# Four pairs of landing places for the edge sums, and the one-hots' transfers on ScalarE's queue

**Profile.** One profiled execution on the slowest core, in us unless ns is written; L12 is line 12 of the kernel. 1 busy time (PEld: TensorE's weight loads), 2 busy tenths in 40 slices (PEclk: granted clock), 3 DMA queues, 4 the chain that ended last, 5 costly groups with the idle time before them and its releaser, 6 DMA issues. The chain is left out here.

```text
span 9971.1 us, 134288 instructions
## 1 busy us (share of the span) xinstructions
PE 5012.1 (50%) x26043; PEld 4108.4 (41%) x26044; DVE 6783.1 (68%) x15119; ACT 2745.2 (28%) x6155; POOL 5008.1 (50%) x5134
## 2 busy tenths in 40 slices
PE   0110145555657888464655554354444364444455
PEld 0110124444626667364234444353444354444444
DVE  9969946666745666675236666777777777777767
ACT  5412225555721222242111111231111142111133
POOL 0037767777766777200027776005777502777700
PEclk9555556666656676698885666795555597555578
DMA  0002222222246777382985555362344274444446
GB/s 13 0 17 50 50 52 51 51 51 51 51 43 196 206 204 205 92 249 67 253 232 154 156 155 138 120 209 76 99 100 100 70 232 132 100 103 101 103 146 193
DMA packets 1108547, 1163.93 MB, mean 117 GB/s; under 512 B 134742, under 2 KB 865663, under 8 KB 1108467
## 3 DMA queue, kind: packets, MB, share of 16 engines
q1 hardware_dynamic: 787779, 670.12, 22.3%
q0 software_dynamic: 187936, 413.32, 18.7%
q10 hardware_dynamic: 132752, 79.71, 2.7%
HBM read 775.30 MB, written 387.30 MB: 117 GB/s over the span
## 5 line engine op out<-in xcount | busy, mean ns | idle before, releaser
L1108 PE MATMUL psum<-sb_qt,sb_fw 128*128 x6688 | 1713.3, 431 | 1782.4 <-DVE sb_xt L994 1757.9
L999 POOL DMA_INDIRECT sb_xt<-scr_tab_xl,sb_xt x1664 | 1658.9, 997 | 1618.8 <-DVE sb_xt L994 1136.1
L1108 PEld LDWEIGHTS psum<-sb_qt,sb_fw 128*128 128x128 f32 x6688 | 1458.4, 306 | 2015.7 <-issue 2015.7
L1157 ACT ACTIVATE sb_fw<-psum 128x512 f32<-128x512 bf16 x840 | 501.4, 597 | 3748.2 <-PE psum L1102 3748.2
L999 POOL DMA_INDIRECT sb_xt<-scr_tab_dst,sb_xt x880 | 844.4, 960 | 284.4 <-issue 261.1
L999 POOL DMA_INDIRECT sb_xt<-scr_tab_kv,sb_xt x832 | 811.2, 975 | 285.3 <-issue 228.2
L999 POOL DMA_INDIRECT sb_xt<-scr_tab_msg,sb_xt x832 | 802.1, 964 | 299.7 <-issue 225.7
L593 POOL DMA_INDIRECT sb_la<-in_edge_attr,sb_kept x672 | 705.0, 1049 | 284.3 <-issue 219.5
L986 DVE TENSOR_TENSOR sb_fw<-sb_iota,sb_dl 128x512 bf16<-128x512 bf16 x840 | 582.7, 694 | 79.1 <-issue 49.4
L1078 DVE TENSOR_TENSOR sb_fw<-sb_xt,psum 128x512 f32<-128x512 f32 x416 | 285.4, 686 | 458.2 <-DMA sb_xt<-scr_tab_xl,sb_xt 456.0
L485 PE MATMUL psum<-sb_ident,sb_tt 128*128 128x128 f32 x448 | 108.5, 423 | 960.1 <-DVE sb_tt L455 789.9
(11 more groups left out here) (412 smaller groups left out, 11194.7 us busy)
## 6 DMA issues: line engine op xcount, KB each, us to landing
sb_xt<-scr_spill SPq DMA_DIRECT2D x832, 256.0 KB, 3.7
scr_spill<-sb_xt SPq DMA_DIRECT2D x624, 256.0 KB, 2.4
sb_tt<-scr_hot SPq DMA_DIRECT2D x832, 128.0 KB, 3.6
scr_spill<-sb_tt SPq DMA_DIRECT2D x208, 256.0 KB, 2.7
scr_tab_msg<-sb_fw SPq DMA_DIRECT2D x50, 1024.0 KB, 9.3
scr_tab_msg<-sb_fw ACTq DMA_DIRECT2D x25, 2048.0 KB, 13.3
scr_attr<-sb_la SPq DMA_DIRECT2D x208, 128.0 KB, 1.8
sb_xt<-scr_attr ACTq DMA_DIRECT2D x208, 128.0 KB
```

Source lines behind the costliest of these rows:

```text
L999: pool.indirect_dma_start(out=ring[:, j, :], out_offset=None, in_=table, in_offset=bass.IndirectOffsetOnAxis(ap=idx[:, j:j + 1], axis=0))\
L1108: m = pe.matmul(qps(b)[:, j, 0:qw], OHT[:, b, j, :], qt[:, bass.ds(tiles[j], 1), :].rearrange("p a q -> p (a q)"), start=True, stop=True)
L1157: act.activation(OHT[:, b, :, :], turned(b), ACT.Copy).then_inc(s_ohc.sem, 1)
```

**Starting point.**

| what | value |
|---|---|
| median of 3 runs | 9996.98 us (9988.94 to 10003.8) |
| profiled execution, its time | 9972.85 us |
| its span | 9971.1 us |
| PE busy | 5012.1 us (50%) |
| DVE (VectorE) busy | 6783.1 us (68%) |
| ACT (ScalarE) busy | 2745.2 us (28%) |
| POOL (GpSimd) busy | 5008.1 us (50%) |
| DMA | 1163.93 MB, mean 117 GB/s |
| L1443 matmuls (four calls of `aggregate`) | 451.8 us and 446.7 us busy, 3328 each |
| L1372 and L1376, the build | 624 and 208 instructions, median 692 ns |

**Task.**

```python
# layer 1 (8 heads)
agg = jax.ops.segment_sum(alpha[..., None] * v_j, dst, num_segments=n)
# layer 2 (one weight for an edge)
msg = proj[src, edge_type] * attn_mean[:, None]
out = jax.ops.segment_sum(msg, dst, num_segments=n_nodes) + bias
# layer 3, twice (4 heads)
out = jax.ops.segment_sum(alpha[:, :, None] * xl[src], dst, num_segments=n_nodes)
```

**Modification.** The landing places of vectors and one-hots become four pairs instead of two, one for each step of a turn; the second half lies in the buffer `KEPT`. The two transfers of one table for a step (one for each group) become one transfer of twice the size. SyncE issues only the vectors', for the same step of the next turn, when VectorE has built from them. ScalarE itself issues the one-hots' behind its two conversions of the step, after it has waited for their completion. Each consumer waits once for a step and no longer for each group.

```diff
-        VIN = over(XT, 0, [T, U, D])
+        VINS = over(XT, 0, [T, U, D]), over(KEPT, 0, [T, U, D])
-        OHB = over(TT, NT * (D + HD) + T * U * P, [T, U, P], BF16)
+        OHBS = over(TT, NT * (D + HD) + T * U * P, [T, U, P], BF16), over(KEPT, T * U * D, [T, U, P], BF16)
...
-            landed = 32
+            landed = 16
+            places = lambda arrays, k: arrays[k // 2][:, 2 * (k % 2):2 * (k % 2) + 2, :, :]
...
                         for e in range(2):
                             n, g = slot(k, e), m * 2 + e
-                            dve.wait_ge(s_land[n].sem, m * landed + (16 * (k // 2) + 16))
+                            if e == 0:
+                                dve.wait_ge(s_land[k].sem, m * landed + landed)
...
-                                t.inc(dve.tensor_tensor(MSG[:, n, :, 0:D], VIN[:, n, :, :],
+                                t.inc(dve.tensor_tensor(MSG[:, n, :, 0:D], places(VINS, k)[:, e, :, :],
...
                 def _(act):
-                    with act.Fori(0, M) as m:
+                    def load(m, k):
+                        act.dma_start(places(OHBS, k), d_hot[bass.ds(m * 2, 2), :, k * U:(k + 1) * U, :].rearrange("g p c d -> p g c d"))\
+                           .then_inc(s_hot[k].sem, 16)
+
+                    def turn_of(m, last):
                         for k in range(T):
                             act.wait_ge(s_sum.sem, m * T + (k - 1 + T))
                             for e in range(2):
...
-                                act.wait_ge(s_hot[n].sem, m * landed + (16 * (k // 2) + 16))
-                                act.activation(hot(nth), OHB[:, n, :, :], ACT.Copy).then_inc(s_oh.sem, 1)
+                                if e == 0:
+                                    act.wait_ge(s_hot[k].sem, m * landed + landed)
+                                act.activation(hot(nth), places(OHBS, k)[:, e, :, :], ACT.Copy).then_inc(s_oh.sem, 1)
+                            if not last:
+                                act.wait_ge(s_oh.sem, m * (2 * T) + (2 * k + 2))
+                                act.sem_inc(s_gate2.sem, 1)
+                                load(m + 1, k)
+
+                    for k in range(T):
+                        load(0, k)
+                    with act.Fori(0, M - 1) as m:
+                        turn_of(m, False)
+                    turn_of(M - 1, True)
...
                 def _(sp):
                     def load(m, k):
-                        for e in range(2):
-                            sp.dma_start(VIN[:, slot(k, e), :, :], d_spill[bass.ds(m * 2 + e, 1), :, k * U:(k + 1) * U, :]
-                                         .rearrange("g p c d -> (g p) c d")).then_inc(s_land[slot(k, e)].sem, 16)
-                            sp.dma_start(OHB[:, slot(k, e), :, :], d_hot[bass.ds(m * 2 + e, 1), :, k * U:(k + 1) * U, :]
-                                         .rearrange("g p c d -> (g p) c d")).then_inc(s_hot[slot(k, e)].sem, 16)
-
-                    def turn_of(m, last):
+                        pair = lambda table: table[bass.ds(m * 2, 2), :, k * U:(k + 1) * U, :].rearrange("g p c d -> p g c d")
+                        sp.dma_start(places(VINS, k), pair(d_spill)).then_inc(s_land[k].sem, 16)
+
+                    for k in range(T):
+                        load(0, k)
+                    with sp.Fori(0, M - 1) as m:
                         for k in range(T):
-                            if last and k >= 2:
-                                continue
                             sp.wait_ge(s_v.sem, ready(m, k, 1))
                             sp.sem_inc(s_gate.sem, 1)
-                            sp.wait_ge(s_oh.sem, m * (2 * T) + (2 * k + 2))
-                            sp.sem_inc(s_gate.sem, 1)
-                            load(m + k // 2, (k + 2) % T)
-
-                    for k in range(2):
-                        load(0, k)
-                    with sp.Fori(0, M - 1) as m:
-                        turn_of(m, False)
-                    turn_of(M - 1, True)
+                            load(m + 1, k)
```

More of the change, by code:

```diff
@@ L1343, in aggregate @@
             s_v, s_sum = sem(tag + "_v"), sem(tag + "_sum")
-            s_land = [sem(f"{tag}_land{n}") for n in range(T)]
+            s_land = [sem(f"{tag}_land{k}") for k in range(T)]
             s_end, s_own = sem(tag + "_end"), sem(tag + "_own")
@@ L1347, in aggregate @@
             loops = heads and not add
-            landed = 32
-            s_oh, s_gate = sem(tag + "_oh"), sem(tag + "_gate")
-            s_hot = [sem(f"{tag}_hot{n}") for n in range(T)]
+            landed = 16
+            places = lambda arrays, k: arrays[k // 2][:, 2 * (k % 2):2 * (k % 2) + 2, :, :]
+            s_oh, s_gate, s_gate2 = sem(tag + "_oh"), sem(tag + "_gate"), sem(tag + "_gate2")
+            s_hot = [sem(f"{tag}_hot{k}") for k in range(T)]
             hot = lambda n: OH4[:, n] if n < T else OH8[:, n - T]
@@ L1372, in build @@
                                 t.inc(dve.tensor_tensor(MSG[:, n, :, 0:D].rearrange("p a (h c) -> p a h c", h=heads),
-                                                        VIN[:, n, :, :].rearrange("p a (h c) -> p a h c", h=heads),
+                                                        places(VINS, k)[:, e, :, :].rearrange("p a (h c) -> p a h c", h=heads),
                                                         bc(la, 3, D // heads), ALU.mult))
                             else:
-                                t.inc(dve.tensor_tensor(MSG[:, n, :, 0:D], VIN[:, n, :, :],
+                                t.inc(dve.tensor_tensor(MSG[:, n, :, 0:D], places(VINS, k)[:, e, :, :],
                                                         bc(ALPHA[:, bass.ds(g * C + k * U, U)], 2, D), ALU.mult))
```

**Predicted.** The prediction took a landing place's round trip as the bound, VectorE next: a call falls from 337 to about 294 us, four calls save 172 us, less a few, so 9997 - 162 = 9835 us, range 9775 to 9940 us.

**Outcome.** Run time went down by 1.4%.

The changed kernel takes 9853.36 us (median of 4 runs, 9847.36 to 9854.72) where the kernel before, run beside it, takes 9992.96 us: ratio 0.9858, 95% interval 0.9841 to 0.9875. That is 139.6 us less. The profiled execution has a span of 9852.9 us.

A forecast was written before the change was run, and what follows sets the result against it.

The forecast's parts named there:

- The round trip sets the pace: In `aggregate`, a landing place's transfers, from first issue to last one-hot ready, took 5.7 us for two steps; a step takes 3.24 us.
- The waits for transfers go: In the last call, one-hot waits (87.9 us on one buffer) and VectorE's 43.3 us for vectors should nearly vanish.
- VectorE is the next limit: In a call, VectorE's 240.37 us busy plus 34.0 us at turns, together 274 us, would bound the time next.
- What VectorE keeps losing: At the turns of the loop in the last call, VectorE would still lose 34.0 us, plus small gaps.
- the last call's 43.3 us of waits: VectorE's waits for the vectors in the last call, expected to nearly vanish; a call falls by 43 us, four calls by 172.
- The DMA engines' floor of 266 us for a call: For the last call's transfers, 0.79 x 337 = 266 us was taken as the least the DMA engines need.
- "a few" us off: Over four calls, a few us were taken from the 172 us saving for DMA engines running near their floor.
- ScalarE has room to issue transfers: In each step ScalarE could fit an issue of 0.33 us: 158 + 34 = 192 us in a call.
- The way to the other side: Strongest counter-case: memory already at its limit and ScalarE's one-hots later, ending at 10080 us; slower by over 0.2%: 0.06.
- A memory that gives no more than 242 GB/s: Part of the counter-case: 242 GB/s is all memory gives, so more transfers in flight only lengthen each.
- The 83 us for one-hots that ScalarE hands over later: Part of the counter-case: ScalarE hands its one-hots over 0.2 us later in each of 416 steps, 83 us.

**Why the prediction was right, and which terms were off.**

The main cause of the measured 139.6 us (9992.96 to 9853.36 us): a landing place, into which a step's vectors and one-hots are transferred, came up again after two steps of work, and its whole trip (issue, landing, use, next issue) took longer than that, 6.2 us against the 5.6 us that VectorE needs for two steps. With four pairs of places and nothing else of the change the ratio to the kernel before is 0.9864, against 0.9858 for the whole change; with the whole change but two pairs it is 0.9993 (0.9983 to 1.0002), no measurable gain.

**The round trip sets the pace: right.** The prediction read 5.7 us from the first issue of a step at 9783.61 to its last widened one-hot at 9789.27. The next issue into the same place gives the whole trip. SyncE's issues in the last call of the kernel before:

```profile
9780.20 0.33 SPq L1468 DMA_DIRECT2D sb_xt<-scr_spill  x1
...
9781.77 0.33 SPq L1470 DMA_DIRECT2D sb_tt<-scr_hot  x1
...
9786.28 0.33 SPq L1468 DMA_DIRECT2D sb_xt<-scr_spill  x1
...
9789.99 0.33 SPq L1468 DMA_DIRECT2D sb_xt<-scr_spill  x1
```

From 9780.20 to 9786.28 it is 6.08 us, and from 9783.61 to 9789.99 it is 6.38 us, where VectorE, after the change, needs 11.12 us for a turn of four steps, or 5.56 us for two. On average two steps took (335.6 - 12.8) / 52 = 6.21 us before, by the mean length of a call of `aggregate` and the 12.8 us to its first addition. With four pairs of places, but the transfers issued one step later so that three steps of room are left, nothing is lost (ratio 0.9854), as 6.2 us against 8.3 us asks.

The end of the second trip was VectorE's: its build ended at 9789.61, after the last one-hot, because it had stood at the head of the turn to read its tile numbers. A kernel that reads them once ahead of the loop (and so adds every turn into the tiles of the first) shows what that stand was worth: 13 us with two pairs of places, 162 us with four.

**The waits for transfers go: right.** VectorE's fell from 219.2 us to none over the four calls, and ScalarE's in the last call from 162 us to 3.0 us.

**VectorE is the next limit: right.** It waits for no transfer after the change. With the tile numbers read once ahead of the loop a call takes 262 us, of which VectorE is busy 233.

**What VectorE keeps losing, set at the 34.0 us that it had stood at the heads of turns in the last call, and small gaps: too small.** The prediction let the waits for transfers vanish and held the rest fixed. But the waits had covered other losses, which came out from under them. Over the four calls:

| VectorE, us | before | after | difference |
|---|---|---|---|
| waits for vectors | 219.2 | 0 | -219.2 |
| "issue" at the head of a turn | 108.2 | 154.6 | +46.4 |
| waits for TensorE before an addition | 32.2 | 100.6 | +68.4 |
| busy, whole kernel | 6783.1 | 6750.8 | -32.3 |
| sum | | | -136.7 |

The calls became 144 us shorter in these two traces. The table holds the growth of 115 us in the second and third row, far more than the 22 us between the forecast saving of 162 us and the measured 140. That the two came so close is in part luck, for two terms erred the other way: the prediction took four times the last call's 43.3 us of waits, 173 us, where the four calls had 219.2 us; and it did not count on 32 us less of busy time. That time fell because the two halves of a build now run back to back, 1.29 us for both, where each took 0.69 us with a wait between.

At 73 of 104 turns the stand at the head had been visible before; now it is at all 104. TensorE, held up behind it, is later with its sums. That is a part of the 68.4 us only: with the tile numbers read once, 77.2 us of such waits are left, and what makes up the rest was not taken apart. Another part is TensorE's clock. In the calls after the change its granted clock fell 27 times to half (1.2 GHz) for 3.4 us, each time shortly after TensorE had stood at the head of a turn, and 10 times before. Turns with such a stretch took 0.95 us more than the others in both kernels (11.90 and 10.95 us after), so 17 more of them cost an estimated 16 us, most of the 22 us by their size. With the tile numbers read once there is none.

**The DMA engines' floor of 266 us for a call: wrong, without effect on the sum.** It came from multiplying the length of the last call by the share of busy time (0.79 x 337), as if that were a fixed amount of work. The same bytes gave 0.82 x 307 = 252 us after the change and, in the first call with the tile numbers read once, 0.91 x 262 = 238 us, at 312 GB/s. The prediction took "a few" us off for DMA engines near their floor; VectorE waited for no transfer.

**ScalarE has room to issue transfers: right, and worth nothing.** With the one-hots' transfers issued by SyncE again, the ratio is 0.9860. ScalarE's busy time in the last call is 144.59 of 307 us.

**The way to the other side did not come.** A memory that gives no more than 242 GB/s is refuted by 267 GB/s after the change and 312 GB/s with the tile numbers read once. The 83 us for one-hots that ScalarE hands over later did not come either, as the equal ratio without its transfers shows.

**What to carry to other kernels.**

For each ring of buffers, compare the whole trip of one buffer (issue, landing, use, the gate for the next issue) with the time that the consumer needs for as many steps as the ring holds; here 6.2 us stood against 5.6 us, and one more step of room took everything there was. A share of 0.79 on the DMA engines was no sign that they were full. When such a wait goes, expect the losses hidden under it to come out, and count them before sizing the gain: here 115 us came out as 219 us went. Reading the tile numbers once in place of in every turn was worth 13 us before the change and 162 us after it.

**What was unexpected of the hardware.**

Merging two transfers of 256 KB into one of 512 KB, and using two queues, moved the time by 0.07% with two places, inside its interval. The Trainium skill, page "DMA: Bandwidth & Descriptors", section "Bandwidth", advises transfers of 1 MiB or more for 75% of the peak. For transfers that overlap, no run here shows a gain from size: four pairs give 0.9864 with transfers of 256 and 128 KB, and 0.9860 with 512 and 256 KB, from the same queue.

Reading 16 tile numbers into registers is one instruction of 1.10 us on VectorE. With the loop's jump and the other register steps there VectorE stands 1.49 us at the head of a turn, about two thirds of one step's additions and builds (2.3 us). The profile counts none of it as busy and shows it as "issue".

Taking it out of 104 turns gave 162 us by the kernel's time, more than the instruction's own 104 x 1.10 = 115 us. In the traces a turn without it is 1.22 us shorter than one at the full clock with it, and the 27 stretches of 3.4 us at half of TensorE's clock, which had followed TensorE's stands at the heads of turns, are gone with it, an estimated 0.95 us each.
